# Where the product of the spans is kept, and in which groups shifted rows are loaded, in a four-layer convolution kernel

## The chip, the cores and the metric

The kernel runs on one core of one Trainium2 chip. The metric is the device time of one execution in microseconds (us): lower is better. The engines are TensorE (PE; its weight loads are shown apart, as PEld), VectorE (DVE), ScalarE (ACT), GpSimd (POOL) and SyncE (SP). SP and POOL also issue the transfers (DMAs).

## The reference

Four layers are applied to `x` of shape (16, 16, 256, 256) in fp32, each as `x = x + layer(groupnorm(x))`. Only the second (layer 1) is touched by the change:

```python
xs = x.reshape(B * C, 1, H, W)
f = mish(conv2d(xs, W1, b1))                     # 4 features of every channel
top, bot = (f[:, :, :H2], f[:, :, H2:])          # upper and lower half of the image
ker = conv2d(jax.nn.relu(conv2d(bot, Wred, bred)), Wspan, bspan)
patches = conv_general_dilated_patches(top, (3, 3), (1, 1), [(1, 1), (1, 1)])
top_inv = (patches * ker[:, None]).sum(axis=2)
shuffled = concatenate([ti, roll(bo, -1, axis=1)], axis=3)
out = mish(conv2d(shuffled.reshape(B, 4 * C, H, W), W2, b2))
```

`ker` is linear in q = relu(Wred * bot + bred): ker = Wspan * q + bspan. So `top_inv` is (sum over the patch of Wspan * top) * q + (sum over the patch of bspan * top). The kernel computes it as two sums of matmuls, a product and an addition.

## The kernel before, in words

The 16 images are worked on one after the other. Per image there are two stages. `middle` ends layer 1 and runs layer 2's first part for the previous image, and runs layer 0 for the next one; at its end ACT writes the normalised image and SP stores it to DRAM (`normalised`, line 312). `features` runs layer 1 in 11 steps, each of two windows of six rows in the upper and in the lower half (the last step has one window). Loop d of `features` (d from 0 to 11) does conv1 of step d and the spans of step d-1. Beside it the loops do the rest of the previous image: layer 2's second pass in loops 0 to 3, the gates of layer 3 in loops 3 to 5, the scaling of its output in loop 6, the stores of the output in loops 6 and 7; and the loads of the next image in loops 8 and 9.

**The order on PE in a loop** is written out by hand:

- `spans_conv1(d, 0)`: the first sums of step d-1 (`span` with part 0, line 453: 96 small matmuls, banks 4 to 7 of PSUM), with conv1 of the lower half of step d (line 426: 16 matmuls) put between them: `turn` 0 at the first of the four turns, from channel groups 0 and 1, and `turn` 1 at the fourth, from groups 2 and 3;
- `second(d, 0)`: three passes of the second convolution (`conv2`, line 500), which reads the rings `near_t` and `near_b`;
- `spans_conv1(d, 1)`: the second sums of step d-1 into the same four banks, so it waits for the product (`ab_mult`), with conv1 of the upper half;
- `second(d, 1)`, then `reduce(d)` (line 438), which again writes these banks and waits for the sum (`ti_made`), then `second(d, 2)`.

**DVE** does in `inverted(i, d, part)`, lines 846 and 849, the product `ti = psum * qt` after part 0 and the sum `ti = psum + ti` after part 1. **ACT** makes `fb` and `ft` (mish of conv1, lines 692 and 681) and `qt` (relu of `reduce`, line 700). **SP** waits for `ti_made` and copies `ti` into the ring `near_t` in six transfers, or seven or four at the ends (`near_top`, line 282); the semaphores `nt_loaded` tell that they have landed. SP also issues the stores of the output (line 291) and the loads of x (line 272), in its one queue. `ti` is one buffer, so the product of a step may be written only when the transfers of the step before have landed:

```python
dve.wait_ge(ab_summed, 2 * t + part + 1)
if part == 0:
    dve.wait_ge(q_made, t + 1)
    if t > 0:
        dve.wait_ge(nt_loaded[(t - 1) % 2], LANDED[0][t - 1])
    V.tensor_tensor(dst, src, qt[:, :, 0:n, :], ALU.mult).then_inc(ab_mult, 1)
```

**POOL** loads the shifted rows `rt` from `normalised` (`load_r`, line 350): per step and half eight transfers, one per window and channel group, each to 30 partitions that begin at 32 times the group. Step d+1 is loaded in loop d. Those of step 0 wait for the stores of the normalised image to land. All eight of a half signal one semaphore, for which PE waits ahead of turn 0. POOL also copies `fb` into the ring `near_b` (`near_bottom`, line 362).

## Time and profile before

| | us |
|---|---|
| median of 3 runs | 5398.75 (5395.99 to 5414.14) |
| profiled execution, own time | 5414.3 |
| its span, first to last instruction | 5412.5 |
| PE busy | 4516.4 (83%) |
| DVE busy | 2486.0 (46%) |
| ACT busy | 2079.4 (38%) |
| POOL busy | 2536.0 (47%) |
| mean granted TensorE clock | 0.917 of full |

The profiled execution is one more run, 15.5 us above the median of the others; the durations in the rows below are its. Busy shares are averages over stages that differ; the views by stretch, by wait and by chain tell what a stretch is bound by. A wait for several semaphores is put down to the one that came last.

### The profile page before, as it was taken

How to read it: one execution, taken by the hardware profiler on the slowest of the kernel's cores; microseconds unless marked ns; L12 is line 12 of the kernel's file. 1: busy time of each engine (PE TensorE's matmuls, PEld its weight loads, DVE VectorE, ACT ScalarE, POOL GpSimd, SP SyncE). 2: the span in 40 equal slices, each digit the busy share in tenths (PEclk: the TensorE clock that was granted, in tenths of full speed). 3: DMA queues.
4: the chain of work that ended last, by engine and by line, in shares of the span. 5: the costliest groups of instructions: out<-in, count | busy, mean ns of one | idle time of the engine just before them, and what ended most of it. 6: DMA issues, size and time to landing. Idle time of an engine off the chain costs nothing.

```text
span 5412.5 us, 174539 instructions
## 1 busy us (share of the span) xinstructions
PE 4516.4 (83%) x78352; PEld 1767.4 (33%) x78352; DVE 2486.0 (46%) x4434; ACT 2079.4 (38%) x2465; POOL 2536.0 (47%) x4107
## 2 busy tenths in 40 slices
PE   4798888989788897988889789897888978888794
PEld 1332333323233332333323333332333323333231
DVE  1236344462534626445363544636346263453626
ACT  2334344333443424443343433334434344343332
POOL 3527437173552726436273361735527264271731
PEclk8998989989898998989989899898989989899896
DMA  4736737366473655836466373664736557374751
GB/s 119 163 105 172 202 95 195 110 178 183 127 205 109 167 151 151 212 100 175 121 184 192 103 189 107 176 186 123 209 109 159 159 152 206 90 194 119 185 157 31
DMA packets 592614, 821.64 MB, mean 152 GB/s; under 512 B 146752, under 2 KB 477312, under 8 KB 591872
## 3 DMA queue, kind: packets, MB, share of 16 engines
q0 software_dynamic: 222720, 471.08, 33.2%
q1 hardware_dynamic: 369152, 339.40, 22.1%
q8 instruction: 620, 10.16, 0.8%
q14 instruction: 122, 1.00, 0.1%
HBM read 400.40 MB, written 134.78 MB: 99 GB/s over the span
## 4 chain that ended last, share of the span: by engine, by line
PE 55%; DMA 13%; DVE 10%; ACT 7%; SPq 6%; POOL 4%; issue 3%; DVEq 0%; ACTq 0%; POOLq 0%
PE psum L500 18%; PE psum L453 13%; DMA near_t<-ti 9%; PE psum L617 8%; PE psum L426 7%; DVE ti L846 4%; PE psum L628 4%; POOL rt L350 3%; PE psum L438 3%; SPq L312 3%; ACT xt L746 2%; SPq L282 2%; DMA normalised<-near_t 2%; DMA near_b<-fb 1%; ACT xt L721 1%
## 5 line engine op out<-in xcount | busy, mean ns | idle before, releaser
L350 POOL DMA_DIRECT2D rt<-normalised x2688 | 1527.7, 573 | 493.8 <-DMA normalised<-near_t 262.0
L453 PE MATMUL psum<-ft,wab 32*32 32x512 f32 x33792 | 1609.6, 615 | 79.3 <-ACT fb L692 37.0
L500 PE MATMUL psum<-near_t,w 128*32 128x512 f32 x5760 | 1432.8, 603 | 21.4 <-ACT psum L705 16.1
L500 PE MATMUL psum<-near_b,w 128*32 128x512 f32 x5664 | 1437.4, 604 | 1.7 <-issue 1.7
L426 PE MATMUL psum<-rt,w 30*32 30x512 f32 x11264 | 1033.3, 650 | 390.6 <-DVE ti L846 198.9
L362 POOL DMA_DIRECT2D near_b<-fb x1056 | 578.0, 570 | 1033.3 <-PE psum L500 983.5
L453 PEld LDWEIGHTS psum<-ft,wab 32*32 32x32 f32 x33792 | 729.8, 106 | 570.1 <-issue 384.4
L846 DVE TENSOR_TENSOR ti<-psum,qt 128x2048 f32<-128x2048 f32 (+1 forms) x176 | 385.9, 2193 | 1085.8 <-DMA near_t<-ti 798.1
L681 ACT ACTIVATE ft<-psum,bcol 128x1024 f32<-128x1024 f32 (+1 forms) x352 | 378.6, 1076 | 955.1 <-PE psum L426 955.1
L849 DVE TENSOR_TENSOR ti<-psum,ti 128x2048 f32<-128x2048 f32 (+1 forms) x176 | 386.2, 2195 | 691.4 <-PE psum L453 557.0
L628 PE MATMUL psum<-xt,wls 128*128 128x512 f32 x1024 | 613.7, 709 | 96.0 <-ACT yt L740 62.6
L692 ACT ACTIVATE fb<-psum,bcol 128x1024 f32<-128x1024 f32 (+1 forms) x352 | 378.3, 1075 | 770.1 <-PE psum L426 704.3
L500 PEld LDWEIGHTS psum<-near_t,w 128*32 128x32 f32 x5760 | 315.1, 110 | 928.3 <-issue 831.8
L617 PE MATMUL psum<-xt,w0s 32*32 32x512 f32 x12192 | 475.5, 655 | 74.5 <-ACT xt L721 73.0
L426 PEld LDWEIGHTS psum<-rt,w 30*32 30x32 f32 x11264 | 245.7, 107 | 724.2 <-DVE ti L846 308.6
L700 ACT ACTIVATE qt<-psum,bcol 128x2048 f32<-128x2048 f32 (+1 forms) x176 | 332.6, 1890 | 290.3 <-PE psum L438 288.2
L369 POOL TENSOR_TENSOR acc<-acc,xt 128x512 f32<-128x512 f32 x256 | 362.5, 1416 | 146.8 <-DVE xt L936 134.6
L705 ACT ACTIVATE psum<-psum,bcol 128x512 f32<-128x512 f32 x256 | 168.9, 660 | 567.8 <-PE psum L500 466.4
L628 PEld LDWEIGHTS psum<-xt,wls 128*128 128x128 f32 x1024 | 185.6, 213 | 511.8 <-issue 346.8
L930 DVE SCALAR_TENSOR_TENSOR yt<-yt 128x512 f32<-128x512 f32 x256 | 244.2, 954 | 177.8 <-ACT yt L740 176.5
L500 PEld LDWEIGHTS psum<-near_b,w 128*32 128x32 f32 x5664 | 305.0, 110 | 10.1 <-issue 8.1
L1020 DVE BATCH_NORM_STATS2 bn<-xt 128x6 f32<-128x512 f32 x256 | 158.0, 680 | 319.3 <-ACT xt L721 319.3
(122 smaller groups left out, 3737.7 us busy)
## 6 DMA issues: line engine op xcount, KB each, us to landing
rt<-normalised POOLq DMA_DIRECT2D x2688, 120.7 KB
near_b<-fb POOLq DMA_DIRECT2D x1056, 128.0 KB
near_t<-ti SPq DMA_DIRECT2D x1040, 128.0 KB
xt<-x_dram SPq DMA_DIRECT2D x512, 128.0 KB
normalised<-near_t SPq DMA_DIRECT2D x496, 129.0 KB, 2.8
out_dram<-xt SPq DMA_DIRECT2D x496, 128.0 KB, 5.9
out_dram<-xt SPq DMA_DIRECT2D x16, 112.0 KB, 4.0
normalised<-near_t SPq DMA_DIRECT2D x16, 96.8 KB, 2.4
```

The source lines that it names most:

```text
L350: pool.dma_start(rt[32 * g:32 * g + 30, 2 * (t % 2) + s % 2, half, 0:GROUPS * PAD - 2], bass.AP(src.tensor, src.offset, [[ROW_N, 10], [1, ...
L362: pool.dma_start(near_b[:, at, 1:SIDE + 1], fb[t % 2][slot::4, :, s % 2, :]).then_inc(nb_loaded[t % 2], 16)
L369: nc.gpsimd.tensor_tensor(acc[:, :].rearrange("p (b w) -> p b w", w=SIDE), acc[:, :].rearrange("p (b w) -> p b w", w=SIDE), blocks(t, 2 * ...
L426: done = nc.tensor.matmul(psum[32 * g:32 * g + 32, a, 0:SIDE * n], w1[row:row + 30, kind, :], rt[row:row + 30, 2 * (t % 2):2 * (t % 2) + n ...
L453: done = nc.tensor.matmul(psum[32 * c:32 * c + 32, 4 + g, 0:SIDE * n], wab[32 * g:32 * g + 32, int(n == 1), part, dx, :], ft[t % 2][32 * g ...
L500: last = nc.tensor.matmul(bank[rows:rows + 32, :], w2[:, kind, tap, :], ring[:, at:at + 2, dx:dx + SIDE], start=(k == 0), stop=(k == TAPS ...
L617: last = nc.tensor.matmul(dst, weight, xt[row:row + 32, at:at + 2, dx:dx + SIDE], start=begin, stop=end)
L628: nc.tensor.matmul(psum[:, y_bank(k) if again else 2 + k % 2, :], wls[:, :], blocks(t, 2 * k, 2), start=True, stop=True).then_inc((z_summe ...
L681: nc.scalar.activation(ft[t % 2][:, 2 * turn:2 * turn + 2, 0:n, 1:SIDE + 1], psum[:, 0:2, 0:SIDE * n].rearrange("p a (s w) -> p a s w", w= ...
L692: nc.scalar.activation(fb[t % 2][:, 2 * turn:2 * turn + 2, 0:n, :], psum[:, 0:2, 0:SIDE * n].rearrange("p a (s w) -> p a s w", w=SIDE), AC ...
L846: V.tensor_tensor(dst, src, qt[:, :, 0:n, :], ALU.mult).then_inc(ab_mult, 1)
L849: V.tensor_tensor(dst, src, dst, ALU.add).then_inc(ti_made, 1)
```

## The change

Two things change. The product of the spans is written back into `qt`, the buffer of q, in place, and only the sum writes `ti`; the wait for the landed transfers moves from the product to the sum, and ACT's next write of `qt` waits for the sum (`ti_made`) instead of the product. The loads of the shifted rows are issued group by group, with the two windows inside, instead of window by window; each half has a semaphore for the groups of turn 0 and one for those of turn 1, and PE waits for one of them ahead of each turn.

```diff
--- before.py
+++ after.py
@@ -164,7 +164,7 @@
         l0_begun, l0_summed, l0_used = sem("l0_begun"), sem("l0_summed"), sem("l0_used")
         n_coef, n_made = sem("n_coef"), sem("n_made")
         n_stored = [sem(f"n_{k}_stored") for k in range(N_SLOTS)]
-        r_loaded = [[sem(f"r_{h}_{k}_loaded") for k in range(2)] for h in ("top", "bottom")]
+        r_loaded = [[[sem(f"r_{h}_{turn}_{k}_loaded") for k in range(2)] for turn in range(2)] for h in ("top", "bottom")]
         f_summed, ft_made, fb_made = sem("f_summed"), sem("ft_made"), sem("fb_made")
         q_summed, q_made = sem("q_summed"), sem("q_made")
         ab_summed, ab_mult, ti_made = sem("ab_summed"), sem("ab_mult"), sem("ti_made")
@@ -182,7 +182,7 @@
         out_made = [sem("out_top_made"), sem("out_bottom_made")]
 
         MADE = 7
-        OUT_DMAS, R_DMAS = 33, 4
+        OUT_DMAS, R_DMAS = 33, 2
 
         def need(eng, on, value):
             if value > 0:
@@ -344,12 +344,12 @@
                     if d < 2:
                         for j in ((range(3, 6), range(0, 3))[half] if d == 0 else range(6, N_PARTS)):
                             pool.wait_ge(n_stored[j % N_SLOTS], landed_n(i, j))
-                    for s in windows(d):
-                        for g in range(GROUPS):
+                    for g in range(GROUPS):
+                        for s in windows(d):
                             src = n_scr[half * (SIDE // 2) + WINDOW * s:half * (SIDE // 2) + WINDOW * s + 10, g * GROUPS * PAD:]
                             pool.dma_start(rt[32 * g:32 * g + 30, 2 * (t % 2) + s % 2, half, 0:GROUPS * PAD - 2],
                                            bass.AP(src.tensor, src.offset, [[ROW_N, 10], [1, 3], [1, GROUPS * PAD - 2]])
-                                           ).then_inc(r_loaded[half][t % 2], 16)
+                                           ).then_inc(r_loaded[half][g // 2][t % 2], 16)
 
             def near_bottom(i, d):
                 t = i * STEPS + d
@@ -413,8 +413,7 @@
 
             def conv1_ready(i, d, half, turn):
                 t = i * STEPS + d
-                if turn == 0:
-                    pe.wait_ge(r_loaded[half][t % 2], loaded(t))
+                pe.wait_ge(r_loaded[half][turn][t % 2], loaded(t))
                 need(pe, ft_made, 2 * t + (turn if half == 0 else 0))
                 need(pe, fb_made, 2 * t + (2 if half == 0 else turn))
 
@@ -696,7 +695,7 @@
                 t = i * STEPS + d
                 n = len(windows(d))
                 act.wait_ge(q_summed, t + 1)
-                need(act, ab_mult, t)
+                need(act, ti_made, t)
                 nc.scalar.activation(qt[:, :, 0:n, :], psum[:, 4:8, 0:SIDE * n].rearrange("p g (s w) -> p g s w", w=SIDE),
                                      ACT.Relu, bias=bcol[:, 0:1]).then_inc(q_made, 1)
 
@@ -836,17 +835,17 @@
             def inverted(i, d, part):
                 t = i * STEPS + d
                 n = len(windows(d))
-                dst = ti[:, :, 0:n, :]
                 src = psum[:, 4:8, 0:SIDE * n].rearrange("p g (s w) -> p g s w", w=SIDE)
+                product = qt[:, :, 0:n, :]
                 dve.wait_ge(ab_summed, 2 * t + part + 1)
                 if part == 0:
                     dve.wait_ge(q_made, t + 1)
+                    V.tensor_tensor(product, src, product, ALU.mult).then_inc(ab_mult, 1)
+                else:
+                    dve.wait_ge(ab_mult, t + 1)
                     if t > 0:
                         dve.wait_ge(nt_loaded[(t - 1) % 2], LANDED[0][t - 1])
-                    V.tensor_tensor(dst, src, qt[:, :, 0:n, :], ALU.mult).then_inc(ab_mult, 1)
-                else:
-                    dve.wait_ge(ab_mult, t + 1)
-                    V.tensor_tensor(dst, src, dst, ALU.add).then_inc(ti_made, 1)
+                    V.tensor_tensor(ti[:, :, 0:n, :], src, product, ALU.add).then_inc(ti_made, 1)
 
             def x_moments(n, k):
                 dve.wait_ge(x_loaded[k % X_SEMS], (n * (PAIRS // X_SEMS) + k // X_SEMS + 1) * 32)
```

Below is what this does to the instructions of three engines (each fence is one piece, of before and then of the change). First DVE, the first two steps of the first image, before:

```order
L846 TENSOR_TENSOR ti<-psum,qt 128x2048 [waits q_made,ab_summed]
L849 TENSOR_TENSOR ti<-psum,ti 128x2048 [waits ab_mult,ab_summed]
L846 TENSOR_TENSOR ti<-psum,qt 128x2048 [waits near_t_even_loaded,q_made,ab_summed]
L849 TENSOR_TENSOR ti<-psum,ti 128x2048 [waits ab_mult,ab_summed]
L846 TENSOR_TENSOR ti<-psum,qt 128x2048 [waits near_t_odd_loaded,q_made,ab_summed]
```

and with the change:

```order
L843 TENSOR_TENSOR qt<-psum,qt 128x2048 [waits q_made,ab_summed]
L848 TENSOR_TENSOR ti<-psum,qt 128x2048 [waits ab_mult,ab_summed]
L843 TENSOR_TENSOR qt<-psum,qt 128x2048 [waits q_made,ab_summed]
L848 TENSOR_TENSOR ti<-psum,qt 128x2048 [waits near_t_even_loaded,ab_mult,ab_summed]
L843 TENSOR_TENSOR qt<-psum,qt 128x2048 [waits q_made,ab_summed]
```

The wait for `near_t_even_loaded` or `near_t_odd_loaded` has gone from the product to the sum; the sizes are the same. Next PE, conv1 of step 0 of the first image (`r_bottom` and `r_top` are the semaphores of the shifted rows; the last number is the parity of the step), before:

```order
L426 MATMUL psum<-rt,w 32x512 [waits r_bottom_0_loaded]
L426 MATMUL psum<-rt,w 32x512 x7
L426 MATMUL psum<-rt,w 32x512 [waits fb_made]
L426 MATMUL psum<-rt,w 32x512 x7
L426 MATMUL psum<-rt,w 32x512 [waits fb_made,r_top_0_loaded]
L426 MATMUL psum<-rt,w 32x512 x7
L426 MATMUL psum<-rt,w 32x512 [waits fb_made,ft_made]
```

and with the change:

```order
L425 MATMUL psum<-rt,w 32x512 [waits r_bottom_0_0_loaded]
L425 MATMUL psum<-rt,w 32x512 x7
L425 MATMUL psum<-rt,w 32x512 [waits fb_made,r_bottom_1_0_loaded]
L425 MATMUL psum<-rt,w 32x512 x7
L425 MATMUL psum<-rt,w 32x512 [waits fb_made,r_top_0_0_loaded]
L425 MATMUL psum<-rt,w 32x512 x7
L425 MATMUL psum<-rt,w 32x512 [waits fb_made,ft_made,r_top_1_0_loaded]
```

Each turn 1 has one more semaphore to wait for, 352 times in all (11 steps, two halves, 16 images). Last ACT, the end of the first step and the next, before:

```order
L700 ACTIVATE qt<-psum,bcol 128x2048 [waits ab_mult,q_summed]
L692 ACTIVATE fb<-psum,bcol 128x1024 [waits near_b_even_loaded,q_summed,f_summed]
L692 ACTIVATE fb<-psum,bcol 128x1024 [waits f_summed]
L681 ACTIVATE ft<-psum,bcol 128x4x256 [waits ab_summed,f_summed]
L681 ACTIVATE ft<-psum,bcol 128x4x256 [waits f_summed]
```

and with the change:

```order
L699 ACTIVATE qt<-psum,bcol 128x2048 [waits ti_made,q_summed]
L691 ACTIVATE fb<-psum,bcol 128x1024 [waits near_b_even_loaded,q_summed,f_summed]
L691 ACTIVATE fb<-psum,bcol 128x1024 [waits f_summed]
L680 ACTIVATE ft<-psum,bcol 128x4x256 [waits ab_summed,f_summed]
L680 ACTIVATE ft<-psum,bcol 128x4x256 [waits f_summed]
```

Only the semaphore of the first row differs. On POOL the same transfers are issued in another order, between the same neighbours; nothing moves on SP.

## Rows read from the trace of the kernel before

**Rows 1.** The page: PE's busy time, and its granted clock in 40 slices.
```profile
PE 4516.4 (83%) x78352; PEld 1767.4 (33%) x78352; DVE 2486.0 (46%) x4434; ACT 2079.4 (38%) x2465; POOL 2536.0 (47%) x4107
...
PEclk8998989989898998989989899898989989899896
```

**Rows 2.** The page: the chain that ended last, shares of the span by line.
```profile
PE psum L500 18%; PE psum L453 13%; DMA near_t<-ti 9%; PE psum L617 8%; PE psum L426 7%; DVE ti L846 4%; PE psum L628 4%; POOL rt L350 3%; PE psum L438 3%; SPq L312 3%; ACT xt L746 2%; SPq L282 2%; DMA normalised<-near_t 2%; DMA near_b<-fb 1%; ACT xt L721 1%
```

**Rows 3.** Waits of DVE and PE: us in total, times, longest us.
```profile
DVE ti L846 <- DMA near_t<-ti: 798.1, 100, 14.2
...
PE psum L426 <- DVE ti L846: 198.9, 100, 6.3
PE psum L426 <- DMA rt<-normalised: 135.7, 32, 21.6
...
PE psum L426 <- issue: 16.5, 34, 2.2
...
PE psum L453 <- issue: 5.8, 6, 1.9
```

**Rows 4.** Timeline of DVE, loop 8 of image 4: start us, us, instruction, [idle before].
```profile
1582.18 2.29 DVE L849 TENSOR_TENSOR ti<-psum,ti 128x2048 f32<-128x2048 f32 x1 [4.54 <-PE psum L453]
1596.59 2.29 DVE L846 TENSOR_TENSOR ti<-psum,qt 128x2048 f32<-128x2048 f32 x1 [12.12 <-DMA near_t<-ti]
1603.43 2.29 DVE L849 TENSOR_TENSOR ti<-psum,ti 128x2048 f32<-128x2048 f32 x1 [4.54 <-PE psum L453]
```

**Rows 5.** Timeline of PE, same loop.
```profile
1593.00 0.62 PE L500 MATMUL psum<-near_t,w 128*32 128x512 f32 x1
...
1598.94 0.61 PE L426 MATMUL psum<-rt,w 30*32 30x512 f32 x1 [3.12 <-DVE ti L846]
...
1603.34 0.62 PE L500 MATMUL psum<-near_t,w 128*32 128x512 f32 x2
```

**Rows 6.** Timeline of SP's queue ahead of it: the issues.
```profile
1569.65 15.41 SPq L291 DMA_DIRECT2D out_dram<-xt  x17
1585.16 4.86 SPq L282 DMA_DIRECT2D near_t<-ti  x6
```

**Rows 7.** By stretch, image 4: from the end of one sum to the next, steps 4 to 10.
```profile
1517.65:1540.55 22.90, 19.41 (x366) 7.93 (x366) 14.41 (x52) 7.20 (x7) 10.53 (x19) 0.93 0.63 144
1540.55:1564.35 23.80, 19.20 (x367) 7.08 (x366) 10.38 (x22) 15.61 (x25) 15.29 (x27) 0.93 0.71 162
1564.35:1584.47 20.12, 18.50 (x368) 6.71 (x360) 4.58 (x3) 7.20 (x7) 9.73 (x18) 1.00 0.97 255
1584.47:1605.72 21.25, 18.13 (x370) 7.41 (x366) 4.59 (x3) 7.98 (x9) 14.74 (x27) 1.00 1.01 287
1605.72:1624.96 19.24, 18.11 (x370) 7.36 (x366) 4.58 (x3) 7.20 (x7) 5.22 (x10) 1.00 0.80 217
1624.96:1643.67 18.71, 18.71 (x364) 7.43 (x360) 9.43 (x12) 6.28 (x9) 4.31 (x8) 1.00 0.71 216
1643.67:1657.29 13.62, 13.62 (x348) 7.62 (x348) 8.86 (x18) 2.61 (x6) 2.33 (x4) 1.00 0.36 118
```
The columns are: us, busy us of PE, PEld, DVE, ACT and POOL (instructions), granted clock, DMA share, GB/s.

**Rows 8.** The same loops as one stretch, of image 5 and of image 4.
```profile
1842.80:1985.60 142.80, 127.16 (x2531) 51.73 (x2531) 56.68 (x105) 54.10 (x70) 61.23 (x110) 0.96 0.75 198
1517.60:1657.30 139.70, 125.73 (x2532) 51.53 (x2532) 56.90 (x105) 54.07 (x70) 62.14 (x111) 0.98 0.76 202
```

**Rows 9.** Waits of PE in loop 6 of image 4.
```profile
PE psum L453 <- ACT ft L681: 4.2, 1, 4.2
```

**Rows 10.** Timeline of POOL and PE, step 0 of image 5: rows of the upper half.
```profile
1742.64 4.55 POOL L350 DMA_DIRECT2D rt<-normalised  x8 [5.92 <-DMA normalised<-near_t]
...
1750.88 1.96 PE L426 MATMUL psum<-rt,w 30*32 30x512 f32 x16 [3.71 <-DMA rt<-normalised]
1754.10 1.96 PE L426 MATMUL psum<-rt,w 30*32 30x512 f32 x16 [1.26 <-ACT ft L681]
```

**Rows 11.** The page: transfers of the shifted rows, count and size.
```profile
rt<-normalised POOLq DMA_DIRECT2D x2688, 120.7 KB
```

## The prediction

> **What bounds the kernel now.** I read the page first. PE is busy 83% of the span and no other engine over half of it, and its granted clock is below full in most slices [rows 1]. So PE's work is the floor, and its idle time, and what the idle time costs in clock, are what a change can win. Next comes the chain that ended last: beside four kinds of matmul it holds the landing of `near_t<-ti` with 9% of the span and the product behind it, `ti` L846, with 4% [rows 2]. A transfer on the chain of a kernel with a busy PE has to show as a wait of PE somewhere. The waits say where: DVE's product waited for that landing 100 times, 798.1 us in all, and PE's line 426 waited for the product 100 times, 198.9 us in all [rows 3]. The second entry is the cost; the first is an idle engine and costs nothing by itself.
>
> One loop shows how. The sum of step 6 ends at 1582.18 + 2.29 = 1584.47. SP's six transfers are issued from 1585.16 to 1590.02 [rows 6], and the next product starts only at 1596.59, after 12.12 us of idle time put down to their landing [rows 4]. PE meanwhile did `reduce`, three passes, the first spans and three more passes, and then stood idle 3.12 us until 1598.94, when the second spans could begin behind the product [rows 5]. Taken without that wait, the second spans would end at about 1603.34 - 3.12 = 1600.2, and the next sum would start there, 15.7 us after 1584.47. The transfers had landed by 1596.59, 12.1 us after it. That is the whole argument: the landing is 3.6 us early for the sum and 3 us late for the product.
>
> The stretches give the price with the clock in it. A step in which nothing waits takes 18.71 us, with PE busy in all of it; the last, short one 13.62 [rows 7]. Steps 4, 6, 7 and 8 of image 4 take 22.90, 20.12, 21.25 and 19.24 us. Step 4 also ran at a granted clock of 0.93, so part of it went at the lower of the two levels, 1.2 instead of 2.4 GHz, and its PE busy time is 19.41 instead of 18.7 us. Step 5 with 23.80 us is different: there PE waits 4.2 us for ACT [rows 9], which is scaling the previous image's output.
>
> **The product in `qt`.** (a) Product and sum read and write as many elements as before, 128 x 2048, so they stay at 2.29 us each [rows 4]; I see no reason for another duration. (b) The product no longer waits for the landing. I price this by stretches, because they hold idle time and clock together. Seven steps without the wait would take five times 18.7, one time 23.8 (ACT sets it, whatever the product does) and 13.6, together 130.9 us. Images 5 and 4 took 142.80 and 139.70 us [rows 8]: 11.9 and 8.8 us too much, in the mean 10.3 us, for 16 images **165 us**. The bound from above is image 5's value everywhere, 190 us, which lies near the 198.9 us of PE's wait [rows 3]; the one from below is half, for the rival on DMAs. (c) ACT's write of `qt` now waits for the sum. It also waits for `reduce`, which itself waits for the sum, so this adds nothing. (d) Behind the sum on DVE are the additions of layer 2 and the gates, in loops 1 to 5; nobody needs them before the sum's natural time, and the landing comes 3.6 us before that. (e) Shorter steps press the transfers together. In steps 6 and 7 the DMA engines are already at 0.97 and 1.01 of their time [rows 7], and SP issues near_t only once its 17 stores are out: it ended them at 1585.06, 0.6 us after the sum [rows 6]. If the sum of step 6 comes 2 to 3 us earlier, SP does not, and the landing is then some 3 us later against the sum. That uses up the 3.6 us of slack nearly to the end. I take a loss of 0.6 us per image, **10 us**, between 0 and the 82 us of the DMA rival.
>
> **The loads by group and turn.** In the steady loops the shifted rows are loaded a loop ahead and no wait shows; an earlier signal gains nothing there. It counts at step 0, where the loads follow the stores of the normalised image: PE waited 32 times for them, 135.7 us, twice per image [rows 3]. For the upper half the eight loads take 4.55 us to issue, 0.57 each, and PE starts at 1750.88, 3.7 us after the last issue [rows 10]. If turn 0 needs the first four alone, their last issue is 4 x 0.57 = 2.3 us sooner, and I take the same 3.7 us from there to the start. The other four have landed by 1750.9, while turn 1 cannot start before 1754.1 - 2.3 = 1751.8, since it waits for ACT's `ft`: they are not late. The lower half gains the same, but its gain is swallowed by the upper half, whose loads wait for stores that land at 1742.6 whatever PE does. So 2.3 us, once per image, less a little where the gates of the previous image have their own chain: 2.2 x 16 = **35 us**. The bounds are 0, if eight transfers share the engines so that the first four land hardly earlier, and the whole wait of 3.7 x 16 = 59 us.
>
> **352 more waits on PE**, one at each turn 1. The trace of before has 352 waits in those places already, with two semaphores. PE's idle time without a releaser on lines 426 and 453 is 16.5 + 5.8 = 22.3 us in all [rows 3], so each costs at most 0.06 us. One more can cost 0 to 22 us; since mostly PE has work queued there I take **6 us**.
>
> **The sum**: 165 - 10 + 35 - 6 = 184 us. From the profiled execution's 5414.3 that gives 5230; from the median of 5398.75, which is 15.5 us less, 5214.75, or **5215 us**.
>
> **One rule speaks against the new order of the loads.** What the rows show: 120.7 KB per load [rows 11] and one issue per 0.57 us [rows 10], that is 212 GB/s, and all eight landed within 3.7 us of the last issue. Before, the groups alternated with each issue; now the first four loads go to partitions 0 to 61 and the next four to 64 to 125.
> The Trainium skill, page "SBUF — State Buffer", section "Door 1: The DMA port swizzle (why `[64,N]` ≈ `[32,N]`)", says that partitions 0 to 63 share eight of the sixteen ports that DMAs write through, and puts these eight at some 218 GB/s. By that rule four loads in a row would run at the rate of issue and leave nothing for `near_t` and `near_b`, which go through the same ports; the sum would come nearer to 5275 than to 5215. The trace of before cannot show it, since its order was mixed, two and two.
>
> **The rivals.**
> - *The DMAs and SP set the pace of steps 6 to 8.* For it: shares of 0.97 and 1.01, and SP's 15.41 us for 17 stores. Against it: steps 5 and 9 beside them have 0.71 and 0.71, so a backlog can drain, and the sum has 3.6 us of slack. Then these steps keep their length and half of the 165 us goes: 5398.75 - (82 + 35 - 6) = 5288. Chance 0.15.
> - *Four loads in a row to the same partitions go slowly.* Turn 0's loads then land no sooner (35 us gone) and the transfers of `ti` among them land later, which I price with 26 us more of the first part: 5398.75 - (165 - 36 - 6) = 5276. Chance 0.08.
> - *The wait only changes its place.* If the landing took over 15.7 us after a sum, the sum would wait, or `conv2` at the second part of an even loop, which reads what step d-2 sent. DVE's longest such wait was 14.2 us [rows 3], so this speaks against it. With the whole first part gone, 5398.75 - 29 = 5370; with the loads' gain gone too, no change. Chance 0.05.
> - *Slower.* A third semaphore in the middle of a section of spans empties PE's queue, and PE stands still at each fourth turn. It decides from 190 / 352 = 0.54 us per wait on. At twice that, 1.1 us, it is 387 us against 190 us won: 5398.75 + 197 = 5596; just past the point, some 5450. The 22.3 us above speak strongly against it. Chance 0.04.
>
> **Numbers.** The forecast has 0.68. Its own range is 5165 to 5265. For 8 in 10 I go to the DMA rival above, with a little room, 5300, and below to the upper bounds: 5398.75 - (190 + 59) = 5150, of which I take 5155, since both would have to hold. About 0.3% (16 us) is what a measurement of this kernel tells from no change. Forecast and the first two rivals are faster, 0.91, and most of the third, so 0.92; 0.04 each for the same and slower.
>
> **What would show it.** Right: the wait of DVE for `near_t<-ti` at the product is gone and hardly returns at the sum; PE's wait at conv1 for the product falls from 198.9 to under 50 us (loops 2 and 3 keep theirs, which is not the landing's); steps 4, 6, 7 and 8 take 18.6 to 20 us and step 5 still 23 to 24; PE's wait for `rt` falls from 135.7 to some 65 us, for both halves; the granted clock rises a little above 0.917. Wrong: DVE waits for the landing at the sum; steps 6 and 7 stay above 20 us with a DMA share over 1; the first turn of step 0 starts as late as before; or idle time without a releaser appears at the fourth turns.

## The result, and the profile after

The changed kernel took 5353.72 us (median of 4 runs, 5335.99 to 5357.01), the kernel before 5399.31 (median of 4 runs). The ratio is 0.9904 with a 95% interval of 0.9875 to 0.9932: faster, by 46 us where 184 were forecast, and above the range of 5155 to 5300. Its profiled execution has a span of 5352.1 us, 60.4 us less than that of before, and a mean granted clock of 0.922 after 0.917; that execution of the kernel before was 15 us above its median, so 46 us is the figure to go by.

The page of the changed kernel: PE's busy time and clock, the software queue with POOL's transfers (packets, MB, share of 16 engines' time), and the chain that ended last.

```profile
PE 4527.1 (85%) x78352; PEld 1748.1 (33%) x78352; DVE 2492.8 (47%) x4434; ACT 2081.6 (39%) x2465; POOL 2539.4 (47%) x4107
...
PEclk7999989999898998989989899998988989899896
...
q0 software_dynamic: 222720, 471.08, 37.9%
...
PE psum L499 23%; PE psum L452 16%; PE psum L616 8%; PE psum L425 8%; POOL rt L350 4%; PE psum L627 4%; SPq L312 3%; DMA near_b<-fb 3%; PE psum L437 3%; DMA normalised<-near_t 2%; POOL near_b L362 2%; ACT xt L720 1%; ACT near_t L789 1%; SPq L272 1%; DMA rt<-normalised 1%
```

The chain has lost what the change aimed at: `near_t<-ti` with 9% and the product with 4% [rows 2] are not among its lines. In their place stand, among others, POOL's copies into the lower ring, `near_b<-fb` with 3% and their issue (L362) with 2%. The third line is the surprise. The page of before says of the same 222720 packets and 471.08 MB:

```profile
q0 software_dynamic: 222720, 471.08, 33.2%
```

The same packets took 37.9% of the engines' time in a shorter span: 0.146 us each in the mean after 0.129 (share x 16 x span / packets).

PE's busy time did not fall; its idle time, the span less the busy time, went from 896 to 825 us, by 71. The waits of DVE, ACT and PE in the changed kernel (us in total, times, longest us):

```profile
ACT fb L691 <- DMA near_b<-fb: 114.4, 32, 5.0
DVE bnx L852 <- DMA xt<-x_dram: 71.4, 73, 2.7
DVE ti L848 <- DMA near_t<-ti: 22.3, 3, 8.7
PE psum L425 <- DMA rt<-normalised: 160.8, 60, 18.0
PE psum L452 <- issue: 102.5, 48, 4.7
PE psum L452 <- ACT fb L691: 54.3, 22, 4.1
PE psum L425 <- DVE qt L843: 22.8, 20, 2.5
PE psum L411 <- DMA near_b<-fb: 18.2, 10, 3.7
```

DVE's 798.1 us for the landing are down to 22.3, and PE's 198.9 us for the product to 22.8 [rows 3]. But PE's idle time as a whole fell by 71 us and not by the 176 between the last two. Its wait for the shifted rows rose from 135.7 to 160.8 and comes 60 times instead of 32, since each turn now waits. The line "issue" of the spans rose from 5.8 to 102.5 [rows 3]; 64.5 of this falls in step 5, where it is mostly the wait for ACT's `ft`, which the view of before puts down to ACT (35.9 us). And three entries on `near_b` and `fb` are larger. Two lines of before to compare:

```profile
ACT fb L692 <- DMA near_b<-fb: 58.8, 19, 4.1
...
PE psum L453 <- ACT ft L681: 35.9, 13, 4.2
```

By stretch, image 4, from the end of one sum to the next (columns as in [rows 7]: us, busy us of PE, PEld, DVE, ACT, POOL, granted clock, DMA share, GB/s); the last two lines are steps 4 to 10 as one stretch, of image 4 and of image 5:

```profile
1491.41:1513.47 22.06, 20.07 (x370) 7.62 (x366) 14.42 (x52) 7.22 (x7) 9.65 (x18) 1.00 0.80 162
1513.47:1537.29 23.82, 19.11 (x363) 6.98 (x362) 10.36 (x22) 15.61 (x25) 14.53 (x25) 0.86 0.73 162
1537.29:1556.30 19.01, 19.01 (x374) 7.01 (x368) 4.58 (x2) 7.20 (x7) 10.57 (x19) 1.00 0.91 249
1556.30:1577.91 21.61, 18.17 (x361) 7.47 (x358) 4.58 (x2) 7.98 (x9) 17.83 (x32) 0.92 1.02 243
1577.91:1598.89 20.98, 20.98 (x382) 8.17 (x374) 4.58 (x3) 7.21 (x7) 2.17 (x4) 0.92 0.77 247
1598.89:1617.55 18.66, 18.08 (x364) 6.77 (x360) 9.53 (x11) 6.28 (x9) 4.31 (x8) 1.00 0.73 212
1617.55:1635.00 17.45, 15.29 (x348) 8.05 (x348) 9.08 (x18) 2.72 (x6) 2.34 (x4) 0.90 0.37 112
1491.41:1635.00 143.59, 130.71 (x2532) 52.05 (x2532) 57.14 (x105) 54.22 (x70) 61.38 (x110) 0.94 0.77 199
1819.58:1961.45 141.87, 130.08 (x2532) 50.77 (x2532) 57.15 (x104) 54.23 (x70) 61.36 (x110) 0.96 0.81 200
```

The forecast for the last two was 130.9 us. Image 4 even took longer than before (139.70, [rows 8]), though no wait for the landing was left at its product; over the 15 images that show these steps in full, the mean fell from 142.25 to 140.38 us. So most of the forecast gain is missing in these same steps, where PE now waits for other things. The step after the sum that ended at 1556.30 shows one case. DVE, POOL and PE in it, and then SP's queue (the issues; start us, us, instruction, [idle before]):

```profile
1557.22 0.54 POOL L362 DMA_DIRECT2D near_b<-fb  x1 [7.96 <-PE psum L499]
1557.75 8.94 POOL L350 DMA_DIRECT2D rt<-normalised  x16
1566.69 3.31 POOL L362 DMA_DIRECT2D near_b<-fb  x6
...
1565.13 2.29 DVE L843 TENSOR_TENSOR qt<-psum,qt 128x2048 f32<-128x2048 f32 x1 [8.83 <-PE psum L452]
1575.62 2.29 DVE L848 TENSOR_TENSOR ti<-psum,qt 128x2048 f32<-128x2048 f32 x1 [8.19 <-DMA near_t<-ti]
...
1575.69 1.07 PE L499 MATMUL psum<-near_t,w 128*32 128x512 f32 x2 [3.44 <-DMA near_b<-fb]
```
```profile
1550.58 9.51 SPq L291 DMA_DIRECT2D out_dram<-xt  x9
1560.19 5.90 SPq L282 DMA_DIRECT2D near_t<-ti  x6
```

The product now starts when PE has done its part, and PE does not wait for it. But SP, still issuing stores, comes to `near_t` only at 1560.19, 3.9 us after the sum (0.7 us before, [rows 4, 6]); the six have landed at 1575.62, 9.5 us after the last issue, where before it was 6.6 us (1590.02 to 1596.59). POOL in the meantime issues 16 loads for 8.94 us ahead of the last six copies into `near_b`, and these land at 1575.69. So the sum waits 8.19 us for the one and the pass behind it 3.44 us for the other, and the next step, in which PE never stands still, runs at a granted clock of 0.92.

### The profile page after: what moved, and what is told of

The parts are those of the page before. It is cut to its first block, busy times and chain, and to the rows that moved or that the text cites. A ratio compares the mean times of both kernels' runs of the same rounds, so it can differ in the third digit from the quotient of the medians.

```text
span 5352.1 us, 174570 instructions
## 1 busy us (share of the span) xinstructions
PE 4527.1 (85%) x78352; PEld 1748.1 (33%) x78352; DVE 2492.8 (47%) x4434; ACT 2081.6 (39%) x2465; POOL 2539.4 (47%) x4107
## 3 DMA queue, kind: packets, MB, share of 16 engines
q0 software_dynamic: 222720, 471.08, 37.9%
q1 hardware_dynamic: 369152, 339.40, 22.8%
## 4 chain that ended last, share of the span: by engine, by line
PE 64%; DMA 7%; POOL 6%; SPq 6%; DVE 6%; issue 6%; ACT 5%; ACTq 0%; POOLq 0%; DVEq 0%
PE psum L499 23%; PE psum L452 16%; PE psum L616 8%; PE psum L425 8%; POOL rt L350 4%; PE psum L627 4%; SPq L312 3%; DMA near_b<-fb 3%; PE psum L437 3%; DMA normalised<-near_t 2%; POOL near_b L362 2%; ACT xt L720 1%; ACT near_t L789 1%; SPq L272 1%; DMA rt<-normalised 1%
## 5 line engine op out<-in xcount | busy, mean ns | idle before, releaser
L452 PE MATMUL psum<-ft,wab 32*32 32x512 f32 x33792 | 1612.4, 600 | 157.1 <-issue 102.5
L499 PE MATMUL psum<-near_t,w 128*32 128x512 f32 x5760 | 1461.9, 612 | 32.3 <-ACT psum L704 15.9
L499 PE MATMUL psum<-near_b,w 128*32 128x512 f32 x5664 | 1462.1, 613 | 6.7 <-issue 6.6
L425 PE MATMUL psum<-rt,w 30*32 30x512 f32 x11264 | 1025.8, 636 | 213.0 <-DMA rt<-normalised 160.8
L362 POOL DMA_DIRECT2D near_b<-fb x1056 | 579.8, 573 | 985.7 <-PE psum L499 941.6
L452 PEld LDWEIGHTS psum<-ft,wab 32*32 32x32 f32 x33792 | 711.8, 105 | 657.6 <-issue 526.3
L843 DVE TENSOR_TENSOR qt<-psum,qt 128x2048 f32<-128x2048 f32 (+1 forms) x176 | 385.9, 2192 | 872.7 <-PE psum L452 840.1
L616 PE MATMUL psum<-xt,w0s 32*32 32x512 f32 x12192 | 463.9, 638 | 74.4 <-ACT xt L720 73.0
```

The source lines that it names most:

```text
L362: pool.dma_start(near_b[:, at, 1:SIDE + 1], fb[t % 2][slot::4, :, s % 2, :]).then_inc(nb_loaded[t % 2], 16)
L425: done = nc.tensor.matmul(psum[32 * g:32 * g + 32, a, 0:SIDE * n], w1[row:row + 30, kind, :], rt[row:row + 30, 2 * (t % 2):2 * (t % 2) + n ...
L452: done = nc.tensor.matmul(psum[32 * c:32 * c + 32, 4 + g, 0:SIDE * n], wab[32 * g:32 * g + 32, int(n == 1), part, dx, :], ft[t % 2][32 * g ...
L499: last = nc.tensor.matmul(bank[rows:rows + 32, :], w2[:, kind, tap, :], ring[:, at:at + 2, dx:dx + SIDE], start=(k == 0), stop=(k == TAPS ...
L616: last = nc.tensor.matmul(dst, weight, xt[row:row + 32, at:at + 2, dx:dx + SIDE], start=begin, stop=end)
L843: V.tensor_tensor(product, src, product, ALU.mult).then_inc(ab_mult, 1)
```

## The experiments

Two questions were open after this: how much each of the two parts did, and why the product's part gave less than its wait. Every kernel ran beside the kernel before, in sets whose medians of before differ by up to 20 us, so the ratios count for more than the times (medians of before: 5419.86 us for the first four, 5417.52 for e5, e6, e7 and e9, 5417.94 for e8, e10 and e11; 5399.31 for the changed kernel). The last columns are the mean of steps 4 to 10 over 15 images, worked out as in [rows 8], and the median duration of the 80640 packets of 4120 bytes of the shifted rows (30 in each of the 2688 loads), counted out of the records of each trace; the groups of rows go to partitions 0 to 29, 32 to 61, 64 to 93 and 96 to 125, so "half" is here partitions 0 to 63 or 64 to 127. Groups 0 and 1 are also the first half of each row of `normalised` in DRAM, and 2 and 3 the second. The median is not the whole of it: every kernel has packets of 0.16 us and a tail of slower ones, and the means lie closer together, 0.236 us in e5, 0.256 in before and e1, 0.257 in e3, 0.258 in e7, 0.293 in e6 and 0.294 in after. The profiled execution of e10 was 39 us faster than its median, so its mean of steps 4 to 10 flatters it a little.

| kernel | loads to the same half in a row | us | ratio (95%) | steps 4 to 10 | packet us |
|---|---|---|---|---|---|
| before | 2 | 5399.31 | 1 | 142.25 | 0.229 |
| after | 4 | 5353.72 | 0.9904 (0.9875 to 0.9932) | 140.38 | 0.292 |
| e1 product only | 2 | 5316.29 | 0.9814 (0.9785 to 0.9843) | 136.83 | 0.227 |
| e2 loads only | 4 | 5492.33 | 1.0133 (1.0102 to 1.0165) | 147.10 | 0.293 |
| e3 window order | 2 | 5306.86 | 0.9805 (0.9771 to 0.9839) | 137.05 | 0.231 |
| e4 group order at step 0 | 2 (step 0: 4) | 5296.89 | 0.9782 (0.9752 to 0.9812) | 136.65 | 0.239 |
| e5 halves alternate | 1 | 5275.87 | 0.9754 (0.9725 to 0.9783) | 135.95 | 0.162 |
| e6 pairs, four in a row | 4 | 5370.39 | 0.9920 (0.9893 to 0.9948) | 140.14 | 0.288 |
| e7 same group twice | 2 | 5319.08 | 0.9821 (0.9796 to 0.9846) | 137.90 | 0.231 |
| e8 e5, e4's step 0 | 1 (step 0: 4) | 5274.40 | 0.9722 (0.9690 to 0.9754) | 136.71 | 0.186 |
| e9 e4, scaling spread | 2 (step 0: 4) | 5231.45 | 0.9656 (0.9629 to 0.9683) | 132.14 | 0.241 |
| e10 e5, scaling spread | 1 | 5205.46 | 0.9590 (0.9561 to 0.9618) | 129.33 | 0.161 |
| e11 before, halves alternate | 1 | 5375.53 | 0.9925 (0.9899 to 0.9951) | 141.00 | 0.160 |

**e1: the product in `qt` alone.** Against the changed kernel, the loads and their semaphores are as before:

```diff
-                    for g in range(GROUPS):
-                        for s in windows(d):
+                    for s in windows(d):
+                        for g in range(GROUPS):
...
-                                           ).then_inc(r_loaded[half][g // 2][t % 2], 16)
+                                           ).then_inc(r_loaded[half][t % 2], 16)
...
-                pe.wait_ge(r_loaded[half][turn][t % 2], loaded(t))
+                if turn == 0:
+                    pe.wait_ge(r_loaded[half][t % 2], loaded(t))
```

> Only the first part of the change: the product stays in qt; the loads keep their old order and one semaphore per half. Theory 1 (four loads in a row to the same half of the partitions make each load slower, and these slow loads hold up near_b and the instruction fetch of PE): the median packet of a load (4120 B) stays at the 0.23 us of before instead of 0.29, PE's idle time without a releaser in the spans stays below 20 us (102.5 with the whole change, in which the 60 us of the ACT-bound step are counted too, so 60 or more of it remain), and the time is 5250 to 5300 us, faster than the whole change. Theory 2 (the shorter steps alone press the transfers together, the order is innocent): the loads' packets are at 0.27 us or more here too, and the time is that of the whole change plus what the earlier first turn was worth, 5370 to 5390 us.

0.9814: the product's part is worth 101 us (1.86% of 5419.86; 85 to 117 by the interval), and the loads' part loses some 49 us of it. In proportion to the kernel before, that is in the range of theory 1; the 5316 us themselves are not, since the kernel before was 20 us slower in this set. The loads' packets stay at 0.227 us, also as by theory 1.

**e2: the loads alone.** The reverse; the product goes to `ti` again:

```diff
-                need(act, ti_made, t)
+                need(act, ab_mult, t)
...
-                    V.tensor_tensor(product, src, product, ALU.mult).then_inc(ab_mult, 1)
...
+                    if t > 0:
+                        dve.wait_ge(nt_loaded[(t - 1) % 2], LANDED[0][t - 1])
+                    V.tensor_tensor(dst, src, qt[:, :, 0:n, :], ALU.mult).then_inc(ab_mult, 1)
```

> Only the second part: the new order of the loads and a semaphore per turn; the product is written to ti as before. Theory 1: the loads' packets are at 0.28 to 0.30 us though no step is shorter, and the 35 us won at step 0 are given back in the steps with full transfers: 5380 to 5420 us, about before. Theory 2: the packets are at 0.23 to 0.24 us, and the time is 5360 to 5370 us.

1.0133, 72 us slower than before. The packets are as slow as theory 1 said, but the cost is much larger: it expected about the time of before. The waits say where:

```profile
DVE ti L845 <- DMA near_t<-ti: 893.0, 105, 19.8
...
PE psum L425 <- DVE ti L845: 256.4, 99, 12.0
```

DVE's product waits 95 us longer for the landing than in [rows 3], and 57 us of it come through to PE. A transfer of `ti` that SP issues as before lands later when POOL's loads are ordered otherwise: from SP's last issue to the landing it takes 5.02 us in the mean, and 4.54 in before. Steps 4 to 10 of image 4 take 149.36 us, at a clock of 0.93:

```profile
1542.40:1691.76 149.36, 127.95 (x2528) 52.81 (x2532) 56.93 (x104) 54.23 (x70) 61.03 (x109) 0.93 0.74 189
```

The order costs 1.3 points here and 0.9 behind the moved product (e1 to after). That the moved product hides part of a later landing would fit, but the intervals of the two costs overlap.

**e3: window by window again, with the semaphores of the turns.**

```diff
-                    for g in range(GROUPS):
-                        for s in windows(d):
+                    for s in windows(d):
+                        for g in range(GROUPS):
```

> The whole change, but the loads in the old order, window by window; the semaphores per turn stay, so turn 0 waits for six of eight loads instead of four. Theory 1: packets at 0.23 us, 5240 to 5290 us. Theory 2: packets as with the whole change, 5355 to 5375 us. The cost of 352 more waits alone is this run against the first one, with about 1.1 us per image won at step 0 (18 us).

0.9805 beside e1's 0.9814: the 352 added waits cost nothing that can be measured. A gain at step 0 could hide a small cost, but steps 4 to 10, where nothing is gained, take 137.05 us after 136.83, which is some 4 us in 16 images. So the loss is in the order, and undoing it wins a whole point, some 50 us, from the changed kernel. The early signal works in the old order too: step 0 takes 116.1 us here, 118.5 in e1 and 115.9 in the changed kernel (medians of 14 images), though turn 0 waits for six loads of eight.

**e4: group by group at step 0 only**, where PE waits for the loads:

```diff
+                    places = ([(g, s) for g in range(GROUPS) for s in windows(d)] if d == 0 else
+                              [(g, s) for s in windows(d) for g in range(GROUPS)])
+                    for g, s in places:
```

> The whole change, but only step 0 of each image is loaded group by group; steps 1 to 10 window by window. Theory 1: the gain at step 0 and the fast loads elsewhere together, 5225 to 5275 us, the best of the four. Theory 2: the same as the whole change, 5345 to 5365 us.

0.9782, 10 us under e3 with intervals that overlap. Step 0 takes 116.1 us, no less than in e3, so four loads instead of six ahead of turn 0 bring nothing that shows in the median, and 0.7 us in the mean (116.9 to 116.2). And steps 0 to 2 together take 167.58 us in e1, 166.86 in e3 and 167.01 here (means of 14 images): of the 2.4 us won at step 0, 0.6 to 0.7 are left two steps later. Both e3 and e4 are some us above the ranges of theory 1, also in proportion to the kernel before, but far from those of theory 2.

**e5: the halves alternate**, one load to each by turns:

```diff
+                    places = [(g, s) for s in windows(d) for g in (0, 2, 1, 3)]
```

> The whole change, but the loads go window by window with the groups in the order 0, 2, 1, 3: each load goes to the other half of the partitions than the one before. Theory 1a (what costs is a run of loads to the same half, 64 partitions): the median packet of a load is at or under the 0.227 us of the old order (0, 1, 2, 3: two and two), and the time is that of the run in window order or a little less, ratio 0.975 to 0.981. Theory 1b (what costs is that two loads in a row write the same 30 partitions and read neighbouring rows of the same four channels): no different from the old order, 0.227 to 0.235 us, ratio 0.980. Theory 2 (the order does not matter) has fallen already: the loads alone took 0.293 us.

0.9754, half a point (31 us) under e3, with intervals that just overlap; e7 below, of the same set and with two loads in a row, is 43 us above e5, with intervals apart. The median packet takes 0.162 us after 0.231, the mean one 0.236 after 0.257. The queue's share, 34.0% in e3, says so too:

```profile
q0 software_dynamic: 222720, 471.08, 31.6%
```

**e6 and e7: is it the half, or the same group twice?** After's order changes both. e6 keeps four loads in a row to one half, but never the same group twice running; e7 takes each group twice running, but never more than two loads to one half:

```diff
+                    places = [(g, s) for pair in ((0, 1), (2, 3)) for s in windows(d) for g in pair]
```
```diff
+                    places = [(g, s) for g in (0, 2, 1, 3) for s in windows(d)]
```

> The whole change, but in the order (group, window) 00, 10, 01, 11, 20, 30, 21, 31: still four loads in a row to the same half of the partitions, so turn 0 can start after four, but no two in a row to the same 30 partitions. Theory 1a: the packet stays at 0.28 to 0.30 us and the time at that of the whole change, ratio 0.988 to 0.994. Theory 1b: the packet falls to 0.23 us and the time to that of the run with the group order at step 0 alone, ratio 0.976 to 0.980.

> The whole change, but with the groups in the order 0, 2, 1, 3 and the windows inside: each group is still loaded twice in a row, but no more than two loads in a row go to the same half. Theory 1a: the packet at 0.225 to 0.235 us, ratio 0.977 to 0.983. Theory 1b: 0.28 to 0.30 us, ratio 0.988 to 0.994.

e6 0.9920 with 0.288 us per packet, as after; e7 0.9821 with 0.231 us, as e1 and e3. The two queue lines of their pages, e6 and then e7:

```profile
q0 software_dynamic: 222720, 471.08, 37.6%
```
```profile
q0 software_dynamic: 222720, 471.08, 34.0%
```

So it is the run of loads to one half that slows the packets, and not the repeated group. The medians fall into three classes, 0.16, 0.23 and 0.29 us, for one, two and four in a row. Whether the half of the partitions does it or the half of the DRAM row, which always changes with it, no run separates.

**e8: e5 with e4's step 0.** 

> The whole change, but with group order at step 0 alone (turn 0 after four loads) and alternating halves (0, 2, 1, 3 in each window) in steps 1 to 10. If the 2.2 us per image that the early turn wins at step 0 stay won, the ratio is 0.969 to 0.972, 0.4 to 0.7 points under the run with alternating halves everywhere (0.9754). If they are given back by step 2, where VectorE's additions set the pace, the ratio is 0.974 to 0.977, and steps 0 to 2 together take as long as there.

0.9722 and 5274.40 us beside e5's 0.9754 and 5275.87: not separated, and between the two expectations. The remedy for step 0 adds nothing measurable to alternating halves.

**e9: e4, with ACT's scaling of loop 6 spread over the three parts of the loop.** Step 5 was the one that the prediction left alone. In the changed kernel, ACT and then PE in it:

```profile
1523.11 7.96 ACT L745 ACTIVATE xt<-xt,obi,osc 128x256 f32<-128x256 f32 x16
...
1531.63 1.09 ACT L680 ACTIVATE ft<-psum,bcol 128x1024 f32<-128x1024 f32 x1
```
```profile
1532.82 1.02 PE L452 MATMUL psum<-ft,wab 32*32 32x512 f32 x1 [4.71 <-issue]
```

ACT makes `ft` only after 16 scalings, and the second spans wait 4.71 us for it (put down to "issue", but they start 0.10 us after `ft` ends, and in before the same wait is put down to ACT). The edit:

```diff
-            def out_half(t):
+            def out_half(t, blocks_of=range(HALF, BLOCKS)):
...
-                    if d == 6 and part == 0:
-                        out_half(t)
+                    if d == 6:
+                        out_half(t, (range(16, 21), range(21, 26), range(26, 32))[part])
```

> The run with the group order at step 0 alone (ratio 0.978), and in it ACT's 16 scalings of loop 6, which it does in one piece of 8 us ahead of the upper half's mish, are spread over the three parts of the loop, 5, 5 and 6. If PE's 4.7 us of idle time in that loop, and the lower clock behind it, are what holds step 5 at 23.8 us, step 5 falls to 20 us or less and the whole to a ratio of 0.965 to 0.972. If another wait of the same length stands behind it (near_b, or the stores that start later), the ratio stays at 0.975 to 0.980.

0.9656, 1.26 points under e4, 65 us. Step 5 of image 4 in e9:

```profile
1484.77:1502.78 18.01, 16.48 (x355) 7.01 (x354) 10.35 (x22) 11.37 (x17) 15.33 (x27) 1.00 0.93 210
```

18.01 us after 23.82, at full clock.

**e10: e5 with the same spreading.** 

> The run with alternating halves everywhere (0.9754), and ACT's 16 scalings of loop 6 spread 5, 5 and 6. If the two gains add up, 0.9754 - 0.0126 = 0.963, so 0.960 to 0.966. If they cover the same wait, 0.966 to 0.972.

0.9590, just under the lower end expected: the spreading is worth 1.6 points here and 1.3 in e4, so the two remedies add up. This is the fastest version, 212 us under before. Image 4:

```profile
1455.39:1587.40 132.01, 127.11 (x2532) 50.38 (x2532) 57.14 (x105) 54.00 (x70) 62.20 (x111) 0.99 0.78 215
```

**e11: the kernel before, with alternating halves.**

```diff
-                        for g in range(GROUPS):
+                        for g in (0, 2, 1, 3):
```

> The kernel before with one edit: the groups of a window are loaded in the order 0, 2, 1, 3. The product still waits for the landing of the transfers of ti, so what the order of the loads does to that landing shows directly. If four in a row (1.013 with the loads' part alone) and two in a row (1) are points of one line, alternating gives a packet of 0.16 us and a ratio of 0.985 to 0.995, by less wait of the product for its landing. If the landing is set by SP's issue, it stays at 1.

0.9925: one line of the kernel before wins 42 us, nearly as much as the whole change. Its product waits less for the landing, and PE less for the product, than in [rows 3]:

```profile
DVE ti L846 <- DMA near_t<-ti: 749.2, 99, 13.6
...
PE psum L426 <- DVE ti L846: 174.1, 93, 6.5
```

## Why the prediction was wrong

The direction and the mechanism of the first part were right, but its term was too large; the second term has the wrong sign. Forecast were 155 us for the product (165 - 10) and 29 for the loads (35 - 6). Measured were 101 (e1) and about -49 (e1 to after).

**(a), right.** Product and sum still take 2.29 us each.

**(b), the 165 us: right in mechanism, over-sized.** PE's wait went, from 198.9 us to 22.8 in the changed kernel and 19.7 in e1, and DVE's too, as forecast. By e1, which has this part alone, steps 4 to 10 take 136.83 us after 142.25: 5.4 us per image are won and not 10.3; PE's idle time in them fell by 6.1 us, from 14.3 to 8.2. The lengths of before were not to blame, since images 5 and 4 had a mean of 141.25. The floor of 130.9 was: it supposed that a step without this wait has no other. Against its 18.7 (steps 4, 6, 7, 8, 9), 23.8 and 13.6 us, e1 has in the mean of 14 images 19.0, 20.4, 19.3, 19.2, 18.9, 24.0 and 16.1. Compared with before, steps 4, 6, 7 and 8 are 8.1 us shorter together, and steps 5, 9 and 10 are 2.7 us longer. Three waits stood close behind the one taken away:
- *ACT's `ft`, steps 5 and 6 (1.9 us above the floor).* I took 23.8 us for step 5 "whatever the product does", and that held. But PE's idle time for the product in it (28.4 us in 16 images, all idle times of PE counted by the semaphore that ended them) only moved to `ft`: 35.9 us there in before, 65.1 in e1, one piece of 4.3 us per image instead of 1.8 and some 2.8. Nothing was won, and the clock lost: over 14 images PE was at the lower of its two levels for 44.8 us in this step, and for 70.2 in e1. e9, which moves ACT's work alone, brought 65 us back.
- *x and DVE's statistics, step 10 (2.5 us above the floor).* Of these, 1.1 were the floor's fault: it took 13.6 us from image 4, where the mean of before is 14.7. In the other 1.4, the first pass of the next stage waits for DVE, which waits for the loads of x: 68.6 us in e1 after 24.8. The shorter steps 4 to 9 leaving the loads less time would explain it. PE's idle time for DVE there rose from 3.0 us in 2 cases to 14.0 in 9, and its time at the lower clock level from 6.8 to 23.9 us (14 images).
- *The lower ring, steps 7 and 8.* The prediction names `near_b` only where it speaks of the ports. POOL issues six copies behind 16 loads (8.94 us), and in the changed kernel they came late once as above, by 3.44 us. In e1 the two steps are 1.1 us above the floor together; how much of that is `near_b` was not separated.

**(e), the 10 us for pressed transfers: not seen in e1, seen in the changed kernel.** In e1 the sum never waits for the landing, and PE waits for it twice, 3.4 us in all, so the moved product alone did not bring this loss. With the new order of the loads the sum waits three times, 22.3 us. In the step above SP came 3.9 us late against the sum, where I had 2 to 3, and the landing took 9.5 us from the last issue, where I had used the 6.6 of before.

**The loads, +35 us: wrong sign.** At step 0 it was right in size: POOL starts issuing at 1720.39, PE starts 5.66 us later and not 8.24 as in [rows 10]. POOL and PE of the changed kernel, the upper half of step 0 of the same image:

```profile
1720.39 9.12 POOL L350 DMA_DIRECT2D rt<-normalised  x16 [6.57 <-DMA normalised<-near_t]
...
1726.05 1.96 PE L425 MATMUL psum<-rt,w 30*32 30x512 f32 x16 [4.26 <-DMA rt<-normalised]
1729.31 1.96 PE L425 MATMUL psum<-rt,w 30*32 30x512 f32 x16 [1.30 <-DMA rt<-normalised]
```

(POOL's 16 are the eight of the upper half and eight of the next step.) That is 2.6 us, where I had said 2.3, with turn 1 waiting for its loads (1.30 us) where I had it wait for ACT; the step was 2.9 us shorter in the median of the images. It was not won as idle time, though: over 14 images PE stood still in step 0 for 22.0 us per image before and 21.5 now, and its wait for the rows rose, where I had it fall to 65 us. What fell is its busy time, from 95.6 to 93.4 us, with 25.6 us at the lower clock level after 30.7. And little of it stayed: steps 0 to 2 together took 166.38 us after 166.99, 0.6 us per image, or after e1's 167.58, 1.2 us: 10 to 19 us in all. The sentence that failed is "In the steady loops ... an earlier signal gains nothing there", which looked at the signal and not at the order: in the steady loops the order made the packets of the loads slower (median 0.23 to 0.29 us, mean 0.257 to 0.294), and the landings of the rings later: from the last issue, `near_t` took 5.2 us in the mean after 4.8 in e3, and `near_b` 4.9 after 4.5; x took the same. There it cost 3.3 us per image (137.05 in e3 to 140.38), 53 us in all; 1.9 of the 3.3 us are idle time of PE.

**The 352 waits, 6 us: nothing** (e1 and e3).

**The rule that spoke against the order pointed the right way.** The runs show median packets of 0.16, 0.23 and 0.29 us for one, two and four loads in a row to one half. What the Trainium skill says in "SBUF — State Buffer", section "Door 1: The DMA port swizzle (why `[64,N]` ≈ `[32,N]`)", that partitions 0 to 63 share eight of the sixteen ports, agrees with these classes; that the ports are the cause was not shown, since the half of the DRAM row changed with them. I had written that the trace of before could not show it. It could not, but the rival built on it had a place and a price, 61 us above the forecast, and the loads' part came out 78 us worse than forecast (29 to -49). 0.08 for it was too little: what spoke against it in my rows was only that eight loads went well, two and two, which is no evidence on four in a row.

**The other rivals.** DMAs and SP as the pace of steps 6 to 8 had a part in the changed kernel: step 7 of image 4 stayed at 21.61 us with a DMA share of 1.02, and e5 won half a point from e3, where only the order of the loads differs. The wait that only changes its place did so in 3 cases, 22.3 us. The third semaphore did nothing that could be measured.

**What stays open.** In the changed kernel PE has idle time in the middle of sections with no semaphore behind it, as here inside a pass of the second convolution:

```profile
1501.62 1.02 PE L499 MATMUL psum<-near_t,w 128*32 128x512 f32 x2
1504.54 0.62 PE L499 MATMUL psum<-near_t,w 128*32 128x512 f32 x1 [1.90 <-issue]
```

Counted over all idle times of PE above 0.25 us whose instruction waits for no semaphore, these are 60 us in after and in e6; 39 in e3, 30 in e1, 19 in e5 and 11 in before. In e2, which has four loads in a row and is the slowest, they are 20. So they go with the run length and with the pace together. That PE's instructions, which are fetched by DMA (620 packets in all in both kernels), come late behind loaded engines would fit; it was only inferred, and no run took it apart.

## What to carry to other kernels

When a wait is taken away, list for each step what is within the same few microseconds behind it (another ring, ACT's block of work, the next load in a queue) before the step is set to its floor: here they held over a third of the expected gain, and moving ACT's work alone won 65 us. The order in which transfers are issued is a quantity of its own, also where nobody waits for them: here, alternating between partitions 0 to 63 and 64 to 127 was the fastest order in both kernels in which it was tried (e5, e11). A gain at one step of a loop should be followed for some steps before it is multiplied by their number.

## What the runs showed of the hardware

- The time of a packet of 4120 bytes into SBUF depends on the transfers issued around it: in the median 0.16 us where single loads alternate between the two halves of the partitions, 0.23 where two in a row go to one half, 0.29 for four in a row (means 0.236, 0.257 and 0.294), at the same bytes, the same number of transfers and the same rate of issue (0.57 us each). Over the kernel with the moved product that is 0.9754, 0.9805 and 0.9904 of the time of before. The two halves were also two halves of each DRAM row.
- PE's clock was low for longer with one idle time than with two that were together as long. In step 5 (e1 against before) PE stood still for 65.1 us in 15 pieces instead of 64.3 us in 29, and was at the lower level for 70.2 us instead of 44.8. e2, with the idle time in two pieces as before, has 46.5 us at the lower level. In image 4 the granted clock of that stretch was 0.93 before and 0.86 in the changed kernel, with 4.20 and 4.71 us as the longest piece. In e9, without the piece, it was 1.00. That the length of the piece is what counts would fit; no run varied it alone.
